# Context chunks turned four in a row, weighing one iteration sooner, and a reordered drain

**Profile.** How to read it: one execution, slowest core, us unless ns; L and a number is a source line. 1 busy time by engine, 2 the same in 40 slices (tenths; PEclk the granted TensorE clock), 3 DMA queues, 4 the chain that set the end, 5 groups by cost and what they waited for, 6 DMA issues and landing times.

```text
span 475.5 us, 5684 instructions
## 1 busy us (share of the span) xinstructions
PE 446.6 (94%) x2045; PEld 313.8 (66%) x2045; DVE 260.4 (55%) x511; ACT 211.1 (44%) x314; POOL 112.7 (24%) x163
## 2 busy tenths in 40 slices
PE   6999899999999997876599999999999999999996
PEld 2587544445545654455488888888788888888884
DVE  3898625664476476631977863554873332433223
ACT  2687554555564573122866645542552111221111
POOL 3401600000000000100000680335226653333330
PEclk9999999999999999897599999999999999999999
DMA  6999707225422451012545620000000000010002
GB/s 223 412 392 383 275 21 266 93 85 178 178 72 107 176 185 60 12 76 90 176 177 178 106 72 21 3 1 0 1 0 1 1 0 1 20 71 1 0 1 88
DMA packets 26844, 49.97 MB, mean 105 GB/s; under 512 B 6208, under 2 KB 6208, under 8 KB 25792
## 3 DMA queue, kind: packets, MB, share of 16 engines
q1 hardware_dynamic: 26816, 49.61, 29.8%
HBM read 47.49 MB, written 2.11 MB: 104 GB/s over the span
## 4 chain that ended last, share of the span: by engine, by line
PE 89%; DVE 6%; ACT 1%; issue 1%; DMA 1%; SPq 1%; DVEq 0%; ACTq 0%
PE bank L1181 12%; PE bank L1183 11%; PE bank L1182 11%; PE bank L1338 7%; PE bank L1352 7%; PE bank L1587 6%; PE bank L1585 6%; PE bank L1367 6%; PE bank L1571 6%; PE bank L1572 6%; PE bank L1188 4%; PE bank L1287 3%; PE bank L1196 2%; DMA wkraw<-wk 1%; PE bank L1541 1%
## 5 line engine op out<-in xcount | busy, mean ns | idle before, releaser
L752 ACT ACTIVATE g<-bank,b1c 128x512 f32<-128x512 f32 x32 | 22.0, 688 | 92.0 <-PE bank L1587 92.0
L560 ACT ACTIVATE mt<-bank 128x512 f32<-128x512 f32 x64 | 38.1, 597 | 39.4 <-PE bank L1338 39.4
L409 POOL TENSOR_TENSOR ln_rs<-ln_ve,neg_half 128x1 f32<-128x1 f32 x24 | 15.0, 623 | 170.3 <-DVE ln_ve L781 169.9
L1161 DVE CAST g_hi<-g 128x512 fp32r<-128x512 f32 x32 | 13.9, 435 | 74.7 <-ACT g L752 74.6
L1585 PE MATMUL bank<-xt_lo,w1s 128*128 128x512 f32 x128 | 50.8, 397 | 0.0
L1587 PE MATMUL bank<-xt_hi,w1s 128*128 128x512 f32 x128 | 50.7, 396 | 0.0
L1571 PE MATMUL bank<-w2s,g_lo 128*128 128x512 f32 x128 | 50.3, 393 | 0.2 <-DVE g_lo L1163 0.2
L1572 PE MATMUL bank<-w2s,g_hi 128*128 128x512 f32 x128 | 50.0, 390 | 0.0
L455 POOL TENSOR_SCALAR w2s<-w2t 128x512 fp32r<-128x512 int8 x32 | 19.8, 620 | 65.9 <-PE bank L1572 65.9
L1352 PE MATMUL bank<-mt,qT 128*64 128x512 f32 x128 | 34.5, 618 | 0.0
L475 ACT ACTIVATE xn<-resid,ln_nb,ln_rs 128x512 f32<-128x512 f32 x24 | 19.3, 811 | 22.9 <-POOL ln_nb L411 22.9
(11 more groups left out here) (230 smaller groups left out, 1024.2 us busy)
## 6 DMA issues: line engine op xcount, KB each, us to landing
ctxr<-ctx SPq DMA_DIRECT2D x8, 1024.0 KB, 9.2
ctx<-ctx SPq DMA_DIRECT2D x8, 1024.0 KB, 6.6
wab<-w1T SPq DMA_DIRECT2D x4, 1024.0 KB, 11.2
wab<-w2T SPq DMA_DIRECT2D x4, 1024.0 KB, 8.0
wgraw<-wgT SPq DMA_DIRECT2D x4, 1024.0 KB, 6.4
wst<-w1T SPq DMA_DIRECT2D x4, 1024.0 KB, 4.8
wst<-w2T SPq DMA_DIRECT2D x4, 1024.0 KB, 5.2
resid<-x SPq DMA_DIRECT2D x4, 512.0 KB, 7.3
```

Of the source, the lines that this page charges most:

```text
L560: act.activation(mt[:, g % 4, :], bank[g % 2][:, :], ACT.Copy).then_inc(mt_ok, 1)
```

**Starting point.**

| quantity | value |
|---|---|
| median of three runs | 479.2 us (476.26 to 480.52) |
| profiled execution, its own time | 477.32 us |
| span of the profile | 475.5 us |
| TensorE busy | 446.6 us (94%) |
| VectorE busy | 260.4 us (55%) |
| ScalarE busy | 211.1 us (44%) |
| GpSimd busy | 112.7 us (24%) |
| share of the chain that ended last: TensorE | 89% |
| granted TensorE clock, mean | 0.978 |

**Task.**

```python
# x (16, 64, 512), ctx (16, 512, 512)
q, k, v = ln(x) @ Wq.T + bq, ctx @ Wk.T + bk, ctx @ Wv.T + bv
s = einsum('btd,bsd->bts', q, k) / sqrt(512)
x = x + softmax(keep_top_32(s)) @ v @ Wo.T + bo
q, k, v, g = split(ln(x) @ Wqkvg.T + bqkvg, 4)
kv = (elu(k) + 1) * v                        # per head
y = couple(causal_conv(kv, wave_kernel))
x = x + ((elu(q) + 1) * y * sigmoid(g)) @ Wout.T + bout
out = x + gelu(ln(x) @ ternary(W1).T + b1) @ ternary(W2).T + b2
```

**Modification.** The eight chunks of an iteration are turned in two runs of four, in banks 0, 1, 3, 6 and then 0, 1, 3, 7; after each run come other turns and then two score steps. The scores use one bank instead of two. Chunk 1 of each iteration is copied by VectorE (`mt1_part`), the other seven by ScalarE. An iteration weighs the pair before it in one piece, at its end, instead of the pair two before it in halves; joining and projecting stay two iterations behind. The fused weights (`wvo_step`) are made in four whole products. In the drain the join and weighing come in another order, with the first layer norm turn, key and value products between them; ScalarE and VectorE issue their splits, copies and layer norms in an order that follows it. Waits and bank maps are adapted to this.

```diff
         def wvo_bank(d):
 
-            return bank[6 + d % 2]
+            return bank[(4, 5, 6, 4)[d]]
+
+        def ctx_bank(j):
+
+            return bank[(0, 1, 3, 6, 0, 1, 3, 7)[j]]
+
+        def copied(i, j):
+
+            return 7 * i + max(j, 1)
...
-            def mt_part(g):
-
-                act.wait_ge(ctx_turned, g + 1)
-                if g >= 4:
-                    act.wait_ge(scored, g // 2 - 1)
-                act.activation(mt[:, g % 4, :], bank[g % 2][:, :], ACT.Copy).then_inc(mt_ok, 1)
+            def mt_part(i, j):
+
+                act.wait_ge(ctx_turned, 2 * DC * i + j + 1)
+                if i or j >= 4:
+                    act.wait_ge(scored, DC * i - 1 + j // 2)
+                act.activation(mt[:, j % 4, :], ctx_bank(j)[:, :], ACT.Copy).then_inc(mt_ok, 1)
...
             for i in range(NT):
-                g = 2 * DC * i
-                mt_part(g)
-                if i >= 1:
-                    scores_part(i - 1)
                 if i == 1:
-                    wvo_hi_part(1)
-                mt_part(g + 1)
-                if i == 2:
-                    wvo_hi_part(3)
-                if i >= 1:
-                    keep_exp(i - 1)
-                mt_part(g + 2)
+                    wvo_hi_part(2)
+                if i >= 2:
+                    am_part(i - 2)
+                mt_part(i, 0)
+                mt_part(i, 2)
+                mt_part(i, 3)
+                if i >= 2:
+                    amt_hi_part(i - 2)
                 if i >= 3:
-                    ln2_apply(i - 3)
-                mt_part(g + 3)
+                    xt_part(NT + i - 3, i - 3, ln2_bank(i - 3))
                 if i == 0:
                     abs_part(7)
-                if i >= 2:
-                    am_part(i - 2)
-                mt_part(g + 4)
-                if i < 2:
-                    wvo_hi_part(2 * i)
-                mt_part(g + 5)
-                if i >= 3:
-                    xt_part(NT + i - 3, i - 3, ln2_bank(i - 3))
-                if i >= 2:
-                    amt_hi_part(i - 2)
-                mt_part(g + 6)
+                    wvo_hi_part(0)
+                if i == 1:
+                    wvo_hi_part(3)
                 if i == NT - 1:
-                    split_hi(0, wk_hi, 0, DC // 2)
-                mt_part(g + 7)
-                if i == NT - 1:
-                    split_hi(0, wk_hi, DC // 2, DC)
+                    split_hi(0, wk_hi, 0, DC)
+                mt_part(i, 4)
+                mt_part(i, 5)
+                mt_part(i, 6)
+                mt_part(i, 7)
                 if i >= 1:
                     at_part(i - 1)
-
-            scores_part(7)
-            keep_exp(7)
-            ln2_apply(5)
+                if i >= 2:
+                    ln2_apply(i - 2)
+                scores_part(i)
+                keep_exp(i)
+                if i == 0:
+                    wvo_hi_part(1)
+
             am_part(6)
             xt_part(NT + 5, 5, ln2_bank(5))
+            split_hi(1, wv_hi, 0, DC // 2)
             amt_hi_part(6)
-            split_hi(1, wv_hi, 0, DC // 2)
+            split_hi(1, wv_hi, DC // 2, DC)
             at_part(7)
-            split_hi(1, wv_hi, DC // 2, DC)
-            ln2_apply(6)
+            act.wait_ge(scored, DC * NT)
+            split_hi(2, wgq_hi, 0, DC)
+            split_hi(3, wgg_hi, 0, DC)
             am_part(7)
             amt_hi_part(7)
+            ln2_apply(6)
             xt_part(NT + 6, 6, ln2_bank(6))
-            act.wait_ge(scored, DC * NT)
-            split_hi(2, wgq_hi, 0, DC)
             ln2_apply(7)
-            xt_part(NT + 7, 7, ln2_bank(7))
-            split_hi(3, wgg_hi, 0, DC)
...
+            def mt1_part(i):
+
+                dve.wait_ge(ctx_turned, 2 * DC * i + 2)
+                if i:
+                    dve.wait_ge(scored, DC * i - 1)
+                dve.tensor_copy(mt[:, 1, :], ctx_bank(1)[:, :]).then_inc(mt1_ok, 1)
+
             for i in range(NT):
-                if i >= 3:
-                    add_att(i - 3)
-                    ln2_stats(i - 3)
+                if i == 1:
+                    wvo_lo_part(2)
+                if i >= 2:
+                    top8(i - 1, 2)
+                mt1_part(i)
+                if i == 1:
+                    top8(i - 1, 2)
                 if i == 0:
                     wvo_lo_part(0)
-                if i == 1:
-                    wvo_lo_part(1)
-                    scales()
-                if i == 2:
-                    wvo_lo_part(3)
+                if i >= 2:
+                    amt_lo_part(i - 2)
                 if i >= 1:
-                    top8(i - 1, 0)
-                    top8(i - 1, 1)
-                if i == 1:
-                    wvo_lo_part(2)
-                if i >= 1:
-                    top8(i - 1, 2)
                     top8(i - 1, 3)
                     kept_part(i - 1)
                 if i >= 3:
                     xt_lo_part(NT + i - 3, i - 3, ln2_bank(i - 3))
-                if i >= 2:
-                    amt_lo_part(i - 2)
                 if i >= 1:
                     rinv_part(i - 1)
-
-            split_lo(0, wk_lo, wk_hi)
-            add_att(5)
-            ln2_stats(5)
-            top8(7, 0)
-            top8(7, 1)
-            xt_lo_part(NT + 5, 5, ln2_bank(5))
+                if i == 1:
+                    wvo_lo_part(3)
+                    scales()
+                if i >= 2:
+                    add_att(i - 2)
+                    ln2_stats(i - 2)
+                if i == NT - 1:
+                    split_lo(0, wk_lo, wk_hi)
+                top8(i, 0)
+                top8(i, 1)
+                if i == 0:
+                    wvo_lo_part(1)
+
             top8(7, 2)
             top8(7, 3)
+            kept_part(7)
             amt_lo_part(6)
-            kept_part(7)
+            xt_lo_part(NT + 5, 5, ln2_bank(5))
             rinv_part(7)
-            dve.wait_ge(am_ps, NT - 1)
-            split_lo(1, wv_lo, wv_hi, 0, DC // 2)
+            split_lo(1, wv_lo, wv_hi)
+            dve.wait_ge(am_ps, NT)
+            split_lo(2, wgq_lo, wgq_hi)
             add_att(6)
+            amt_lo_part(7)
             ln2_stats(6)
-            split_lo(1, wv_lo, wv_hi, DC // 2, DC)
-            amt_lo_part(7)
-            xt_lo_part(NT + 6, 6, ln2_bank(6))
-            dve.wait_ge(am_ps, NT)
             add_att(7)
             ln2_stats(7)
-            split_lo(2, wgq_lo, wgq_hi)
 
...
             def chunk(i, j):
 
-                g, b, d = 2 * DC * i + j, 2 * i + j % 2, j // 2
+                b, d = 2 * i + j % 2, j // 2
                 if d == 0:
                     pe.wait_ge(ctx_in[b % 8], 16 * (b // 8 + 1))
-                if g < 2:
-                    pe.wait_ge(q_ok, g + 5)
+                if j == 3:
+                    if i == 0:
+                        pe.wait_ge(mix_ok, 1)
+                    elif i == 1:
+                        pe.wait_ge(wvo_lo_ok, 3)
+                    elif i == 2:
+                        pe.wait_ge(mt_ok, copied(1, 3))
+                    else:
+                        pe.wait_ge(x1_ok, i - 2)
+                elif j == 7:
+                    if i == 0:
+                        pe.wait_ge(xbias_ok, 1)
+                    elif i == 1:
+                        pe.wait_ge(mt_ok, copied(0, 7))
+                    else:
+                        pe.wait_ge(amt_lo_ok, i - 1)
+                elif j == 5:
+                    pe.wait_ge(mt1_ok, i + 1)
+                elif j >= 4:
+                    pe.wait_ge(mt_ok, copied(i, j - 4))
+                elif i:
+                    pe.wait_ge(mt_ok, copied(i - 1, j + 4))
                 else:
-                    pe.wait_ge(mt_ok, g - 1)
+                    pe.wait_ge(q_ok, (5, 6, 8)[j])
                 for c in range(SC):
-                    ins = pe.transpose(bank[g % 2][:, token(c)], ctx_tile(b)[:, c, token(d)], ident[:, :])
+                    ins = pe.transpose(ctx_bank(j)[:, token(c)], ctx_tile(b)[:, c, token(d)], ident[:, :])
                 ins.then_inc(ctx_turned, 1)
 
-            def score(s):
-
-                pair, d = s // DC, s % DC
-                pe.wait_ge(mt_ok, 2 * s + 2)
+            def score(pair, d):
+
+                pe.wait_ge(mt_ok, copied(pair, 2 * d + (d > 0)))
                 if d == 0:
-                    if pair < 2:
-                        pe.wait_ge(q_ok, 7 + pair)
+                    pe.wait_ge(mt1_ok, pair + 1)
+                    if pair:
+                        pe.wait_ge(scores_ok, pair)
                     else:
-                        pe.wait_ge(scores_ok, pair - 1)
+                        pe.wait_ge(q_ok, 2 * DC)
                 for par in range(2):
                     b = 2 * pair + par
-                    ins = pe.matmul(bank[2 + pair % 2][par * T:par * T + T, :], qT[:, d, b * T:b * T + T],
-                                    mt[:, (2 * s + par) % 4, :], start=(d == 0), stop=(d == DC - 1))
```

(160 more changed lines are left out.)

**Estimate beforehand.** The prediction took TensorE to bound the loop and the order of work to bound the drain. It summed 479.2 - 5 (loop) - 17 (idle) - 5 (clock) + 2 (start) = 454 us, range 447 to 464.

**After the run.** The edit saved 6.6% of the run time.

The kernel after takes 446.16 us, median of four runs (445.58 to 447.19); the kernel before took 477.73 us in its four runs up to then. The ratio is 0.9337, with a 95% interval of 0.928 to 0.9395: faster by 6.6%, and just outside the forecast range, 0.84 us under its lower end of 447. The two profiled executions took 477.32 and 447.19 us, with spans of 475.5 and 445.4 us, so 30.1 us are to be found in the traces.

A forecast was written before the change was run, and what follows sets the result against it.

The forecast's parts named there:

- the start: At the start, the first score step waits for VectorE's copy behind the score constant (end 55.40): about 2 us of new idle.
- Idle time in the drain: In the drain, VectorE evicts the first key product after the layer norms are done; hardly any idle stays, 17 us back.
- the 12.9 us of waiting: In the old drain, TensorE's wait for the first key eviction, which VectorE issues behind the last layer norms: 12.9 us.
- Slow clock in the drain: In the drain, time lost at half clock after each wait comes back: some 5 us, an estimate.
- its upper bound of 10.5 us: In the drain, the most that slow clock could cost by the mean clock: 61.82 x 0.17 = 10.5 us.
- The loop: In the loop, about nine fewer operand-kind changes per iteration give an estimated 0.9 us, or 5 us over six full iterations.
- The forecast's 0.1 us per change: In the loop, each change of operand kind costs about 0.1 us, from eight blocks in 1.03 us and four in 0.66.
- The strongest way to a slower kernel: In the loop, VectorE's copy behind a top-search round delays the first score step 3.5 us in eight iterations: 28 us, 482 us.

**Why the prediction was right in direction and short in size.**

The main cause of the gain is the new order of the drain. It alone, on the old loop, brought the kernel from 478.77 to 453.71 us; put back alone, in the new kernel, it cost 23 us (469.18 us in one run, against 446.16). The forecast of 454 us added up four terms, and three of them held. The step that failed is the fourth, the start: 2 us lost were forecast and 2.0 us were gained, because a line of the change on GpSimd was passed over. That put the time, 446.16 us, below the range of 447 to 464; without that line the kernel takes 448.77 us.

- **Idle time in the drain, forecast 17 us back: right.** The stretch from the end of weighing pair 6 to the first query product went from 81.20 to 58.89 us, and TensorE's idle time in it from 17.80 to 1.61. The forecast named the mechanism for the key evictions (VectorE moves a finished key product out of its bank), VectorE's queue behind the last layer norms, and in the kernel after the first eviction does start 4.3 us ahead of the product that needs it (196.73 and 201.02 us). It read one thing wrongly: the 12.9 us of waiting were not all for the first eviction but 5.25 us for the first and 7.64 for the second, which stood behind the low part of tile 7 and a weight split. And it left out half of the mechanism: TensorE, VectorE and ScalarE each work their lists in turn, and an old list on either side brings waits back. With TensorE's order old the kernel took 460.09 us, with that of VectorE and ScalarE 461.64, with both 469.18 (one run each).
- **Slow clock in the drain, forecast 5 us back: right, 6.1 measured.** The same 258 matrix operations were busy for 63.40 us at a mean granted clock of 0.87 before, and for 57.28 us at 1.00 after. The clock fell to 1.2 GHz after TensorE's three waits of 4.92, 5.25 and 7.64 us: the granted clock was 0.52, 0.50 and 0.50 in the 3.53, 3.97 and 5.25 us behind them, and products there took 0.63 us in place of 0.39. The cause was forecast; that the size came so close is in part luck, since only its upper bound of 10.5 us was worked out.
- **The loop, forecast 5 us back: right, 5.8 measured.** From the first chunk to the end of weighing pair 6 took 131.16 us before and 125.40 after, and with the rest of the kernel alike the new loop is worth 6.2 us on the old drain and 4.9 on the new one. A full iteration went from 16.23 to 15.10 us with TensorE busy throughout, 1.13 against the 0.9 estimated from fewer changes between kinds of work: eight chunks went from 4.39 to 3.56 us, four score steps from 4.04 to 3.63. The forecast's 0.1 us per change does not follow from the two durations that it gave (1.03 and 0.66 us), which both contain the pipeline's depth; by the starts, a chunk of four blocks took 0.45 us in a row and 0.49 to 0.59 beside other work. The 1.13 us are 6.8 over six iterations, of which 1.0 did not arrive; two short new waits at the beginning, 0.74 us for a query piece and 0.37 for a context load, are of that size. The longer of them is not there in every execution: with the old drain put back, the new loop took 124.58 us without it.
- **The start, forecast 2 us lost: wrong sign.** The step said that the first score step would wait about 2 us for a copy that VectorE issues behind the score constant, with the constant at its old time. That wait is real only at the old time: with GpSimd's bias additions let go early again, the first score step waits 1.73 us and the kernel takes 448.77 us. But the change also has GpSimd wait for the score constant before those additions, and the forecast passed over this line. The additions had run beside VectorE's small constants and made them several times longer (1.24 us in place of 0.29 for the absolute kernel values). Without that company the constant is ready at 50.70 us instead of 55.40, TensorE's wait of 2.0 us for the kernel values goes too, and the first chunk starts at 50.41 instead of 52.46. The one line is worth 2.7 us in the old kernel (475.39 against 478.07, ratio 0.9948, 0.9929 to 0.9966) and 2.6 us in the new one. Of the 4 us between forecast and trace that leaves 1.4; some 1.1 of them are that in the new kernel with early additions TensorE waited only 0.88 us for the kernel values, since one of VectorE's two operations was not lengthened there.

So the sum is -5.8 - 16.2 - 6.1 - 2.0 = -30.1 us by the profile, against -25 forecast, and 4 of these 5 us are the start alone. The other 3 us between 454 and 446.16 are scatter and no step of the forecast: it started from a median of 479.2 us, which came to 477.73 with a fourth run, and the profiled execution of the kernel after, 447.19 us, is the slowest of its four.

The strongest way to a slower kernel, VectorE's copy behind a round of the top search holding up each iteration, did not happen: in an iteration of the kernel after the copy ends at 102.92 us and the first score step starts at 103.11, with TensorE busy throughout. It was close: from the second iteration on, only 0.1 to 0.3 us lay between the two.

**What to carry to other kernels.**

Where several engines hand work around a ring, an idle stretch has to be walked through on every queue, and the orders changed together: here the new order on TensorE alone, or on VectorE and ScalarE alone, took 8 or 9 us off a drain of 82.71 us, and both together took off 24. A wait that the profile puts down to one operation is often owed to what its engine issued just ahead of it. And read every line of a diff on every engine, the idle ones too: the bias additions were urgent for nobody, and holding them back 5 us was worth half a per cent (2.7 of 478.07 us).

**What the runs showed of the hardware that was not expected.**

GpSimd's additions of tiles in SBUF lengthened VectorE's work beside them, and VectorE's trace shows this as longer operations and not as a wait: the product of two SBUF tiles took 1.41 us instead of 0.28 and the 128x8 sum for the score constant 1.01 instead of 0.23, while a 128x512 operation with one input in PSUM took 0.68 to 0.69 either way. An operation is not lengthened each time: with the additions early in the new kernel, the same product took 0.28 us while they were running. The Trainium skill, "SBUF — State Buffer", section "Who interferes with whom", says that a VectorE instruction with two SBUF inputs contends with a GpSimd instruction that reads SBUF, that `tensor_scalar` can do so by a faster mode, and that one with at most one SBUF input outside such modes does not. The rows here agree but for that one product.

The same short wait did not always cost the same clock. In the kernel before TensorE waited 2.00 us for the absolute kernel values, and the 14 operations behind it took 3.13 us at a granted clock of 1.00; with the new drain on the old loop, a kernel that is the same up to there, the wait of 2.01 us was followed by the same 14 operations in 4.68 us, at a mean granted clock of 0.64:

```profile
49.48:54.16 4.68, 4.67 (x14) 3.68 (x15) 4.37 (x11) 1.38 (x3) 4.68 (x4) 0.64 1.04 386
```

These are 1.55 us more for the same work. Why the clock fell in one execution and not in the other stays open.
